# Key weights and identity right behind the context, and the context split ahead of the fold

### What is the reference?

```python
q = _conv1x1(Wq, query).reshape(B_, H, D, Lq)
k = _conv1x1(Wk, context)
v = _conv1x1(Wv, context)
...
attn = jnp.einsum('bhdi,bhdj->bhij', q, k) * scale
attn = jax.nn.softmax(attn, axis=-1)
out = jnp.einsum('bhij,bhdj->bhdi', attn, v).reshape(B_, Cq, Lq)
return _conv1x1(Wo, out) + bo[None, :, None] + query
```

### Which lines change?

The first load of the weights becomes two transfers, the key half with a semaphore of its own, `first_loaded`, and the query half; the identity is issued between them, ahead of x and of the columns. In PLAN the step csplit of L0 stands ahead of spread. DVE's wait for `consts_in` and the two reductions of the fold move from its start into the spread step of L0. POOL waits for `first_loaded` at piece 0 and for the rest of load 0 at piece 1. PE waits for `consts_in` at ksel and qsel of L0 and no longer at its start.

```diff
--- before.py
+++ after.py
@@ -189,7 +189,7 @@
 
 def make_plan():
 
-    plan = [("spread", L0, 0), ("csplit", L0, 0), ("xsplit", L0, 0)] + chunk("k", L0, 0) + chunk("q", L0, 0)
+    plan = [("csplit", L0, 0), ("spread", L0, 0), ("xsplit", L0, 0)] + chunk("k", L0, 0) + chunk("q", L0, 0)
     plan += [("ksel", L0, 0), ("v", L0, 0), ("qsel", L0, 0)]
 
     def from_context(st):
@@ -483,7 +483,7 @@
         x_loaded, consts_in, setup, row_loaded = sem("x_loaded"), sem("consts_in"), sem("setup"), sem("row_loaded")
         c_loaded, c_high, c_low = sem("c_loaded"), sem("c_high"), sem("c_low")
         mask_loaded, mask_ready = sem("mask_loaded"), sem("mask_ready")
-        w_loaded = [sem(f"w_loaded{i}") for i in range(RAW_LOADS)]
+        w_loaded, first_loaded = [sem(f"w_loaded{i}") for i in range(RAW_LOADS)], sem("first_loaded")
 
         w_high, w_high_dve, w_ready, w_used = sem("w_high"), sem("w_high_dve"), sem("w_ready"), sem("w_used")
         in_ready, in_act, in_dve = sem("projected"), sem("projected_taken_act"), sem("projected_taken_dve")
@@ -651,10 +651,12 @@
                     sp.dma_start(w_raw[:, ld % RAW_LOADS, 0:LOADS[ld]], t["weights"][ld, :, 0:LOADS[ld]]
                                  ).then_inc(w_loaded[ld % RAW_LOADS], 16)
 
-                load(0)
+                first = PIECE_AT[0][3]
+                sp.dma_start(w_raw[:, 0, 0:first], t["weights"][0, :, 0:first]).then_inc(first_loaded, 16)
+                sp.dma_start(ident[:, :], t["ident"]).then_inc(consts_in, 16)
+                sp.dma_start(w_raw[:, 0, first:LOADS[0]], t["weights"][0, :, first:LOADS[0]]).then_inc(w_loaded[0], 16)
                 sp.dma_start(stage_x(L0)[:, :, :], t["x"][0].rearrange("(k p) n -> p k n", p=P)).then_inc(x_loaded, 16)
                 sp.dma_start(col[:, :], t["cols"]).then_inc(consts_in, 16)
-                sp.dma_start(ident[:, :], t["ident"]).then_inc(consts_in, 16)
 
                 def load_row(r):
                     sp.dma_start(bias_row[:, r % 2, :], t["bias_rows"][r].partition_broadcast(P)).then_inc(row_loaded, 16)
@@ -794,7 +796,10 @@
                 for n, ld, at, cols in PIECES.values():
                     if n in C_SPLITS:
                         split_context(C_SPLITS[n])
-                    if at == 0:
+                    if n == 0:
+
+                        pool.wait_ge(first_loaded, 16)
+                    elif at == 0 or n == 1:
                         pool.wait_ge(w_loaded[ld % RAW_LOADS], 16 * (ld // RAW_LOADS + 1))
                     src = w_raw[:, ld % RAW_LOADS, at:at + cols]
                     high, low = (part[:, n % SPLIT_SLOTS, 0:cols] for part in w2)
@@ -965,9 +970,11 @@
 
                 for e in range(2):
                     linked(nc.vector.memset(raw(q_stack[64 - 64 * e:128 - 64 * e, e, :]), 0.0))
-                dve.wait_ge(consts_in, 16 * 2)
-                nc.vector.tensor_reduce(fold[:, 0:32], ident[:, :].rearrange("p (j r) -> p r j", r=32), AX.X, ALU.add)
-                linked(nc.vector.tensor_reduce(fold[:, 32:96], ident[:, :].rearrange("p (j r) -> p r j", r=64), AX.X, ALU.add))
+                def set_fold():
+
+                    dve.wait_ge(consts_in, 16 * 2)
+                    nc.vector.tensor_reduce(fold[:, 0:32], ident[:, :].rearrange("p (j r) -> p r j", r=32), AX.X, ALU.add)
+                    linked(nc.vector.tensor_reduce(fold[:, 32:96], ident[:, :].rearrange("p (j r) -> p r j", r=64), AX.X, ALU.add))
 
                 def set_spread(st):
 
@@ -990,7 +997,9 @@
                 for kind, st, i in PLAN:
                     if kind == "spread":
 
-                        if st is not L0:
+                        if st is L0:
+                            set_fold()
+                        else:
                             dve.wait_ge(spread_ready, SPREAD_END["q", ATTENTIONS[ATTENTIONS.index(st) - 1].name, 0])
                         set_spread(st)
                     elif kind == "keymask":
@@ -1213,7 +1222,6 @@
 
             @block.tensor
             def _(pe):
-                pe.wait_ge(consts_in, 16 * 2)
                 pe.wait_ge(setup, 3)
                 seen = set()
 
@@ -1304,6 +1312,8 @@
                         first, n = SPREAD_AT[kind, st.name], CHUNK[kind, st.name, i]
                         outs = SPREAD_END[kind, st.name, i] - first
                         high, low = SPREAD_FROM[st.name, kind]
+                        if st is L0:
+                            pe.wait_ge(consts_in, 16 * 2)
                         pe.wait_ge(spread_set, min(ATTENTIONS.index(st) + 1, 4))
                         pe.wait_ge(part_low, n + 1)
                         if kind == "q" and ("k", st.name, 0) in SPREAD:
```

### Where does the old version spend its time?

One profiled execution on the slowest core, in us unless ns is written; L12 is line 12 of the kernel. 1 busy time (PEld: TensorE's weight loads), 2 busy tenths in 40 slices (PEclk: granted clock), 3 DMA queues, 4 the chain that ended last, 5 costly groups with the idle time before them and its releaser, 6 DMA issues.

```text
span 618.6 us, 11634 instructions; the slowest of 8 cores (613.6 to 618.6 us)
## 1 busy us (share of the span) xinstructions
PE 546.1 (88%) x4102; PEld 434.0 (70%) x4102; DVE 377.6 (61%) x830; ACT 317.9 (51%) x799; POOL 314.2 (51%) x399
## 2 busy tenths in 40 slices
PE   1899999967889889999999999887897798778997
PEld 1666666954578779977777787555884497457975
DVE  5678875766465365455655555653569569956542
ACT  2598996385342214445535535541368536853221
POOL 6552000911259999796367257022203994114995
PEclk9999999998699999999999999999899699969999
DMA  8181500497025556895685675500057539602440
GB/s 244 57 214 26 138 1 3 106 240 217 1 47 189 156 170 196 250 253 150 170 243 158 179 210 160 147 2 1 17 165 212 154 103 239 204 1 69 147 160 34
DMA packets 37960, 84.00 MB, mean 136 GB/s; under 512 B 4240, under 2 KB 19216, under 8 KB 37904
## 3 DMA queue, kind: packets, MB, share of 16 engines
q1 hardware_dynamic: 37904, 83.28, 47.4%
HBM read 70.15 MB, written 13.11 MB: 135 GB/s over the span
## 4 chain that ended last, share of the span: by engine, by line
PE 58%; DVE 12%; POOL 9%; DMA 8%; issue 7%; ACT 4%; SPq 3%; POOLq 0%; ACTq 0%; DVEq 0%
POOL w_low L812 9%; PE in L419 9%; PE in L421 8%; PE in L420 8%; PE turn L1432 8%; PE mix L1467 8%; PE score L1416 5%; DMA w_raw<-in_weights 4%; PE score L1404 3%; PE in L1467 2%; SPq L708 2%; DVE score L1115 2%; DVE probs L1118 2%; PE mix L1473 1%; PE in L1432 1%
## 5 line engine op out<-in xcount | busy, mean ns | idle before, releaser
L812 POOL TENSOR_TENSOR w_low<-w_raw,w_high 128x256 fp32r<-128x256 f32 x336 | 252.6, 785 | 93.2 <-DVE w_high L1017 89.0
L807 POOL TENSOR_SCALAR w_high<-w_raw 128x1024 fp32r<-128x1024 f32 (+1 forms) x50 | 50.2, 1004 | 195.9 <-PE in L421 127.2
L895 ACT ACTIVATE probs<-score,neg_max 128x512 f32<-128x512 f32 x128 | 88.9, 695 | 32.6 <-DVE neg_max L1106 31.8
L1432 PE MATMUL turn<-ident,probs 128*128 128x128 f32 x560 | 88.1, 281 | 12.1 <-ACT probs L895 11.7
L1432 PEld LDWEIGHTS turn<-ident,probs 128*128 128x128 f32 x560 | 69.8, 144 | 28.0 <-ACT probs L895 16.1
L1106 DVE TENSOR_REDUCE neg_max<-score 128x1 f32<-128x512 f32 x128 | 84.3, 682 | 2.1 <-PE score L1416 1.8
L905 ACT ACTIVATE turned<-turn 128x512 f32<-128x512 f32 x105 | 62.5, 595 | 39.8 <-PE turn L1432 39.8
L1467 PE MATMUL mix<-turned,v 128*32 128x128 f32 (+2 forms) x608 | 58.1, 366 | 3.6 <-issue 2.2
L895 ACT ACTIVATE probs<-probs,neg_max 128x256 f32<-128x256 f32 x96 | 47.8, 500 | 22.4 <-DVE neg_max L1118 22.4
L1416 PE MATMUL score<-k_stack,q_stack 128*128 128x512 f32 x128 | 44.3, 430 | 1.6 <-DMA q_stack<-scratch_q_l 1.6
L419 PE MATMUL in<-c_high,w_high 128*128 128x256 f32 (+1 forms) x100 | 30.2, 302 | 13.8 <-DVE c_low L1021 13.1
(11 more groups left out here) (184 smaller groups left out, 1360.6 us busy)
## 6 DMA issues: line engine op xcount, KB each, us to landing
w_raw<-in_weights SPq DMA_DIRECT2D x83, 512.0 KB, 6.0
k_stack<-scratch_k_l SPq DMA_DIRECT2D x14, 512.0 KB, 7.6
scratch_k_l<-chunk_parts SPq DMA_DIRECT2D x8, 512.0 KB, 3.6
scratch_q_l<-chunk_parts SPq DMA_DIRECT2D x8, 512.0 KB, 4.7
q_stack<-scratch_q_l SPq DMA_DIRECT2D x14, 256.0 KB, 6.1
k_stack<-scratch_k_l SPq DMA_DIRECT2D x24, 128.0 KB, 4.5
k_stack<-scratch_k_l3c SPq DMA_DIRECT2D x16, 128.0 KB, 3.7
bias_row<-in_bias_rows SPq DMA_DIRECT2D x5, 256.0 KB, 5.9
```

Of the source, the lines that this page charges most:

```text
L807: nc.gpsimd.tensor_scalar(high, src, 1.0, 1.0, ALU.mult, ALU.mult).then_inc(w_high, 1)
L812: ins = nc.gpsimd.tensor_tensor(low[:, at_part], src[:, at_part], raw(high)[:, at_part], ALU.subtract)
L895: ins = nc.scalar.activation(probs[:, u % PROB_SLOTS, e * st.keys:(e + 1) * st.keys], src[:, e * st.keys:(e + 1) * st.keys], ACT.Exp, scal ...
L1432: ins = nc.tensor.transpose(turn_bank(st, i)[:, a:a + P], probs[:, u % PROB_SLOTS, b:b + P], ident[:, :])
```

### How long did it take before?

| | before |
|---|---|
| time, median of 2 runs | 621.3 us (620.31 to 622.29) |
| the profiled execution's own time | 620.43 us |
| its span on the slowest core | 618.6 us |
| spans of the eight cores | 613.6 to 618.6 us |
| PE busy | 546.1 us (88%) |
| DVE busy | 377.6 us (61%) |
| ACT busy | 317.9 us (51%) |
| POOL busy | 314.2 us (51%) |
| chain that ended last, PE / DVE / POOL / DMA | 58% / 12% / 9% / 8% |

### What was expected?

In the first 20 us the key projection was taken to wait for a chain (identity, fold, spread, context split), not work. Query matmuls 2.6 us earlier, about 0.3 given back, leave 2.3: 621.3 - 2.3 = 619.0 us, range 616.6 to 621.4.

### Faster or slower?

Run time went down by 0.55%.

| | before | after |
|---|---|---|
| time, median | 622.57 us (40 runs) | 619.85 us (41 runs) |
| profiled execution's own time | 620.43 us | 616.14 us |
| span of the slowest core / of all eight | 618.6 / 613.6 to 618.6 us | 614.3 / 607.2 to 614.3 us |
| PE busy | 546.1 us (88%) | 545.8 us (89%) |

The ratio of after to before is 0.9945, with a 95% interval of 0.9927 to 0.9963. Of 622.57 us that is 3.4 us less (2.3 to 4.5). (The ratio leaves disturbed runs out and the medians of the table don't, so it isn't their quotient.)

A forecast was written before the change was run, and what follows sets the result against it.

The forecast's parts named there:

- the last constant would come as late as before: Start of the kernel: with the columns last, behind the input, the last constant lands at 10.2 us again.
- The prediction's other case: Start of the kernel: the columns land at 8.9 us, as before, and the saving is up to 3.3 us.
- the key matmuls would run from about 8.1 us: PE's start: six key matmuls run from about 8.1 to 10.7 us, 5 us earlier, which isn't the gain.
- the query matmuls would start 12.8 and end at 15.4: PE after the input's split: query matmuls start near 12.8 us, end at 15.4 instead of 18.04, 2.6 us less.
- about 0.3 us of the 2.6 go back: PE's value matmuls: PE starts and pauses, so they may run partly at the lower clock, costing about 0.3 us.
- the rest stays to the end: All later stages, a chain of PE, ACT and DVE: the remaining 2.3 us of saving stays, giving 619.0 us.
- The way to the other side: Value matmuls and later loads: low clock and loads shifted together take back all and 1 us more, 622.3; no separate chance.

### Why was the prediction right, and what it mis-sized?

**The cause of the gain.** It is the order of work on DVE. With the order alone (the context's split ahead of the fold, and PE's wait for the constants at their first use), and the transfers as before, the kernel took 0.9938 of the time before (0.9911 to 0.9964) and the first score came at 20.52 us as a mean over the cores, as after the whole change (20.61; 23.36 before). With the transfers alone, key weights and identity right behind the context, the ratio was 1.0003 (0.9971 to 1.0034) and the first score came at 23.71. Before, DVE's queue put the wait for both constants, the fold and the spread in front of the context's split, whose input had been ready since 5.64 us. From the last constant the query matmuls stood behind fold and spread, context split and six key matmuls: 5.6 us (fold at 10.66, query at 16.29, means over the cores). With the context split and the keys done earlier there remain fold, spread and half of the input's split: 2.5 us (10.68 to 13.16).

**That the last constant would come as late as before, although the identity goes first: right, with some luck in the size.** The fold starts at 10.68 us as a mean, before at 10.66. The identity landed at 6.1 us on the slowest core, but the semaphore counts the columns too, and those were now last. That they would land when the identity had was put down without a sum. In two other kernels with the new transfers the fold started at 11.18 us (transfers alone) and 11.35 us (the changed kernel with PE held to the constants); with the old transfers and the new order it started at 10.84. The input came later as well: its high part started at 10.34 us as a mean, before at 9.45. So the new transfers brought forward neither the last constant nor the input. The prediction's other case, columns at 8.9 us and up to 3.3 us saved, didn't occur; its own terms add up to 3.9 (10.2 - 8.9 = 1.3, on top of 2.6). In the kernel before, the columns landed at 8.9 us on the slowest core, ahead of the input (9.5) that had been issued before them. The Trainium skill, DMA: Bandwidth & Descriptors, section Queues, rings and completion order, says that completion isn't first in, first out for one issuing engine; that trace agrees.

**That the key matmuls would run from about 8.1 us and that this wouldn't be the gain: the second half was right, the time 1.3 us off.** They started at 9.41 us as a mean. On the slowest core the low half of the key weights took POOL 2.25 us where I had counted 1.40, beside DVE's context split, which took 1.49 where 1.22 had been its time alone. In the kernel with only the new order those two lay apart on its slowest core and took 1.40 and 1.23; there the split ran beside the high half of the weights, which began 0.49 us behind it and took 1.21 us in place of 0.62. The Trainium skill, SBUF — State Buffer, section SBUF: two separate sides, has a GpSimd operation that reads that memory and a DVE operation with two inputs in it share a port pair, which the one that starts first holds while the other waits. The rows agree: each time the one that began later lost, after the change DVE 0.27 us (behind the high half of the weights) and then POOL 0.85, with the order alone POOL 0.59 and DVE next to nothing. The late keys cost nothing that the runs show: with PE held to the landing of the constants, keys at 11.37 us, the ratio was still 0.9947 (0.9917 to 0.9977), and from the fold to the first score it took 9.70 us in its profile, not more than the 9.93 of the changed kernel.

**That the query matmuls would start 12.8 and end at 15.4 in place of 18.04, 2.6 us less: the mechanism right, the term too small.** As means over the cores the query matmuls start at 13.16 us, 3.13 us earlier than before (16.29), and end at 15.71 in place of 18.61, 2.9 us less. I read the term from the slowest core of the kernel before, whose query started at 15.79 and ended at 18.04, half a microsecond earlier than the mean of the cores; the sum holds for all cores only from the mean. Moving the fold behind the input's split brought the query 0.6 us further forward, to 12.54, which shows that the fold and spread are what holds it now. What comes next behind them is the input's landing on four cores and the key matmuls on the other four.

**That about 0.3 us of the 2.6 go back, as PE pauses and the value matmuls may run partly at the lower clock: the mechanism right in the main, the size a guess that came out at 0.15.** No sum stood behind the 0.3. From the query's start to the first score it took 7.45 us after (20.61 - 13.16) and 7.07 before (23.36 - 16.29), so 0.38 us of the 3.13 go back and 2.75 reach the first score. Of these 0.38, 0.23 lie in the query matmuls themselves, whose lower clock the predicted end at 15.4 us had counted already; behind them 0.15 go back (2.90 to 2.75). The loss goes with the pause: after the change PE idled 0.36 us or less ahead of the query on three cores, and there the first score came 6.58 to 6.80 us behind the query's start; on the five that idled 0.63 to 1.76 us it came 7.63 to 8.60 us behind. On those five the query matmuls started at least 0.42 us apart to the last, the lower level; on the three the steps fell to 0.23 us. With later keys and so little or no pause it took 7.05 us (the order alone) and 6.96 us (the changed kernel with PE held to the constants). The value matmuls ran at the lower level for the most part on one core, and at their start on a second.

**That the rest stays to the end, 2.3 us: it stays, and it is more.** The measured saving is 3.4 us (2.3 to 4.5), so 2.3 lies at its edge and the 2.75 of the first score well inside. With the order alone the span, averaged over cores and over the runs compared, was 613.8 us against 616.9, 3.1 us less, where its first score was 2.84 earlier (23.36 - 20.52). So no loss of the head start behind the first score is seen. What the change's saving has beyond 2.75 us isn't shown to be more than the interval allows.

**The way to the other side**, 1 us slower than before, was a clock kept low through the value matmuls, with later loads shifted into one another. The first half was seen on one core (core 2, below), within a mean loss of 0.38 us; of the second nothing showed in the time.

### What carries over to other kernels?

In an engine's queue, look for a wait that stands in front of work which doesn't need it: here two reductions waiting for a late constant held a split whose input had been there for 6 us, and moving them took about 3 us off, while bringing the constant's transfer forward took off nothing. Before a transfer is moved, look at what else its semaphore counts; the last of them sets the time. (A semaphore of its own for the identity, by which the fold could start when it lands at about 6 us, wasn't tried.) Read such a term on all cores, since the slowest core over the whole span needn't be typical of the stretch.

### What did the runs show of the hardware that was not expected?

The clock came up at different times on different cores. After the change core 2 idled 1.76 us ahead of its query and ran its values slowly (timeline of PE on core 2):

```profile
13.63 0.77 PE L419 MATMUL in<-x_high,w_high 128*128 128x512 f32 x1 [1.76 <-DVE x_low L1035]
...
15.47 0.63 PE L420 MATMUL in<-x_low,w_high 128*128 128x512 f32 x1
15.90 0.63 PE L421 MATMUL in<-x_high,w_low 128*128 128x512 f32 x1
...
19.07 0.41 PE L419 MATMUL in<-w_high,c_high 128*128 128x256 f32 x1
19.28 0.41 PE L420 MATMUL in<-w_low,c_high 128*128 128x256 f32 x1
...
20.00 0.28 PE L421 MATMUL in<-w_high,c_low 128*128 128x256 f32 x1
```

Core 1, which had next to no pause (0.14 us), ran the same values fast (timeline of PE on core 1):

```profile
12.59 0.77 PE L419 MATMUL in<-x_high,w_high 128*128 128x512 f32 x1
...
13.79 0.39 PE L419 MATMUL in<-x_high,w_high 128*128 128x512 f32 x1
14.02 0.40 PE L420 MATMUL in<-x_low,w_high 128*128 128x512 f32 x1
...
16.05 0.28 PE L419 MATMUL in<-w_high,c_high 128*128 128x256 f32 x1
16.16 0.28 PE L420 MATMUL in<-w_low,c_high 128*128 128x256 f32 x1
```

For 256 columns the steps from start to start are 0.21 us on core 2 until 19.70 us and 0.11 to 0.12 us on core 1, near those of the 1.2 and the 2.4 GHz level (256 columns / 1.2 GHz are 0.213 us, / 2.4 GHz 0.107). The length of the pause alone doesn't settle when the clock comes up: core 5 idled 1.76 us too, and its values went at 0.12 us a step. Core 1's first score came at 19.39 us, core 2's at 22.23, core 5's at 21.10.

The view of stretches (bounds, length, busy time and instructions of PE, PEld, DVE, ACT and POOL, granted clock, DMA share, GB/s) has this for core 2:

```profile
17.00:20.00 3.00, 3.00 (x19) 2.38 (x12) 1.89 (x3) 1.31 (x3) 2.92 (x5) 1.00 0.11 31
```

The granted clock stands at 1.00 although nearly all of core 2's value matmuls there step at the lower level, so at this start the level has to be read from the steps.
